# Transport attention: the division of the output and the residual add go from VectorE to GpSimd, the statistics four slots later

### What does this kernel compute?

```python
def _sot(q):
    qn = q / (jnp.linalg.norm(q, axis=-1, keepdims=True) + 1e-08)
    C = jnp.where(eye, DIAG_VAL, 1.0 - jnp.einsum('bhnd,bhmd->bhnm', qn, qn))
    log_K = -C / OT_REG
    for _ in range(SINKHORN_ITERS):          # 10
        log_u = log_marg - jax.nn.logsumexp(log_K + log_v[..., None, :], axis=-1)
        log_v = log_marg - jax.nn.logsumexp(log_K + log_u[..., :, None], axis=-2)
    z = jnp.exp(log_u[..., :, None] + log_K + log_v[..., None, :])
    z = z / jnp.max(z, axis=(-2, -1), keepdims=True)
    return jnp.where(eye, 1.0, z)
...
attn = jax.nn.softmax(_sot(q) * scale, axis=-1)
out = jnp.einsum('bhnm,bhmd->bhnd', attn, v)
out = out.transpose(0, 2, 1, 3).reshape(B, N, C)
out = jnp.einsum('bnc,oc->bno', out, w_proj) + b_proj
```

### Which lines change?

The multiplication by the reciprocals (`divide_rows`) and the residual add (`add_rows`) become GpSimd operations. In each stage GpSimd's order is: divide for `done`, mask and split the kernels of `pre`, add for `done`. VectorE keeps the reciprocals and the bias add; its statistics stand in slot 17 instead of 13 and wait for GpSimd's add. VectorE also waits for the last division before it overwrites `l1_o`.

```diff
-            for g in range(L1_GROUPS):
-                kernel_lo(2 * g)
-                first_x(g)
-                kernel_lo(2 * g + 1)
+            def divide_rows(g):
+                pool.wait_ge(sem("t_rec"), g + 1)
+                if g > 0:
+                    pool.wait_ge(*after("t_oturned", g))
+                nc.gpsimd.tensor_tensor(l1_on.rearrange("p (k d) -> p k d", d=HD),
+                                        l1_o.rearrange("p (k d) -> p k d", d=HD + 1)[:, :, 0:HD],
+                                        l1_rec.unsqueeze(2).to_broadcast([P, 2 * HEADS, HD]),
+                                        ALU.mult).then_inc(sem("t_on"), 1)
+
+            def add_rows(g):
+                pool.wait_ge(*after("t_out", g + 1))
+                rows = hs[:, 2 * g:2 * g + 2, :]
+                nc.gpsimd.tensor_tensor(rows, rows, l1_t1, ALU.add).then_inc(sem("t_added"), 1)
+
+            for stage in range(-1, L1_GROUPS + 3):
+                pre, done = group(stage + 1), group(stage - 3)
+                if done is not None:
+                    divide_rows(done)
+                if pre is not None:
+                    kernel_lo(2 * pre)
+                    first_x(pre)
+                    kernel_lo(2 * pre + 1)
+                if done is not None:
+                    add_rows(done)
@@ vector
             def normalize_o(g):
                 dve.wait_ge(*after("t_pv", g + 1))
+                if g > 0:
+                    dve.wait_ge(*after("t_on", g))
                 link(nc.vector.scalar_tensor_tensor(
                     out=l1_o, in0=l1_vx[:, 2 * g:2 * g + 2].rearrange("p s h d -> p (s h d)"),
                     scalar=float(np.exp(SCALE) - 1.0), in1=ps[1][:, 2, 0:2 * HEADS * (HD + 1)],
                     op0=ALU.mult, op1=ALU.add))
                 o = l1_o.rearrange("p (k d) -> p k d", d=HD + 1)
-                link(nc.vector.reciprocal(l1_rec, o[:, :, HD]))
-                nc.vector.tensor_tensor(l1_on.rearrange("p (k d) -> p k d", d=HD), o[:, :, 0:HD],
-                                        l1_rec.unsqueeze(2).to_broadcast([P, 2 * HEADS, HD]),
-                                        ALU.mult).then_inc(sem("t_on"), 1)
+                nc.vector.reciprocal(l1_rec, o[:, :, HD]).then_inc(sem("t_rec"), 1)
 
             def l1_out(g):
-                rows = hs[:, 2 * g:2 * g + 2, :]
                 dve.wait_ge(*after("t_proj", g + 1))
                 nc.vector.tensor_tensor(l1_t1, ps[1][:, 2, 0:2 * C].rearrange("p (s c) -> p s c", s=2),
                                         const("l1_pb").unsqueeze(1).to_broadcast([P, 2, C]),
                                         ALU.add).then_inc(sem("t_out"), 1)
-                dve.wait_ge(*after("t_out", g + 1))
-                link(nc.vector.tensor_tensor(rows, rows, l1_t1, ALU.add))
+
+            def l1_stats(g):
+                dve.wait_ge(sem("t_added"), g + 1)
                 for t in range(2 * g, 2 * g + 2):
                     nc.vector.bn_stats(allstats[:, t, :], hs[:, t, :]).then_inc(sem("n5_mv"), 1)
@@ slots of VectorE, done
                         if p == 13:
                             l1_out(done)
+                        if p == 17:
+                            l1_stats(done)
```

### What did one profiled run look like?

One profiled execution on the slowest core, in us unless ns is written; L12 is line 12 of the kernel. 1 busy time (PEld: TensorE's weight loads), 2 busy tenths in 40 slices (PEclk: granted clock), 3 DMA queues, 4 the chain that ended last, 5 costly groups with the idle time before them and its releaser, 6 DMA issues.

```text
span 1388.4 us, 41363 instructions
## 1 busy us (share of the span) xinstructions
PE 1074.2 (77%) x17997; PEld 849.5 (61%) x18016; DVE 823.3 (59%) x2086; ACT 498.0 (36%) x1062; POOL 239.7 (17%) x249
## 2 busy tenths in 40 slices
PE   6999999988999996629999508379988898863350
PEld 3666666656777775526777307378888888752130
DVE  4555565545777666524444337246777877647686
ACT  2444444444566643223444204312344321241220
POOL 3300000335000000270000271333333330000000
PEclk9999999999999998559999858569888989655565
DMA  7400000222100000231111120000000000000001
GB/s 241 133 25 25 25 25 25 77 60 83 53 2 2 2 2 12 72 112 47 49 53 53 45 73 0 1 3 4 4 4 4 4 4 4 3 1 0 0 0 45
DMA packets 33351, 47.83 MB, mean 34 GB/s; under 512 B 5187, under 2 KB 26134, under 8 KB 33046
## 3 DMA queue, kind: packets, MB, share of 16 engines
q1 hardware_dynamic: 30102, 38.89, 9.6%
q0 software_dynamic: 3072, 6.30, 1.5%
HBM read 32.76 MB, written 12.41 MB: 33 GB/s over the span
## 4 chain that ended last, share of the span: by engine, by line
PE 58%; DVE 20%; ACT 7%; POOL 6%; issue 4%; SPq 3%; DMA 1%; ACTq 0%; DVEq 0%; POOLq 0%
PE ps L1218 9%; PE ps L783 6%; PE ps L1095 4%; PE ps L1120 4%; PE ps L890 3%; PE ps L788 3%; POOL rows_dram L696 2%; PE ps L1003 2%; PE ps L981 2%; POOL big L704 2%; PE ps L804 2%; PE ps L1268 2%; PE ps L959 2%; PE ps L1106 2%; PE ps L908 2%
## 5 line engine op out<-in xcount | busy, mean ns | idle before, releaser
L1218 PE MATMUL ps<-big 128*128 128x32 bf16 x7680 | 215.2, 180 | 41.5 <-DVE big L2069 26.4
L1218 PEld LDWEIGHTS ps<-big 128*128 128x128 bf16 x7680 | 205.7, 99 | 51.7 <-DVE big L2069 29.8
L783 PE MATMUL ps<-big,consts 128*128 128x512 f32 x192 | 99.4, 644 | 11.1 <-DVE consts L1659 10.5
L1700 DVE TENSOR_REDUCE big<-ps 128x6 bf16<-128x1536 f32 x32 | 56.2, 1757 | 77.9 <-PE ps L804 77.9
L2057 DVE TENSOR_REDUCE big<-ps 128x24 f32<-128x48 f32 x160 | 32.8, 205 | 104.2 <-PE ps L1218 103.0
L717 POOL TENSOR_SCALAR_AFFINE_SELECT big<-big 128x1536 f32<-128x1536 f32 (+1 forms) x32 | 49.8, 1579 | 207.6 <-ACT big L1599 207.6
L1613 ACT ACTIVATE big<-big 128x128 f32<-128x128 f32 x192 | 56.9, 387 | 59.7 <-DVE big L2098 59.7
L1599 ACT ACTIVATE big<-ps,neg_reg 128x1536 bf16<-128x1536 f32 (+1 forms) x32 | 47.5, 1537 | 76.3 <-PE ps L1203 76.3
L1550 ACT ACTIVATE big<-ps 128x512 f32<-128x512 f32 x78 | 34.2, 488 | 106.3 <-PE ps L1095 106.3
L1822 DVE TENSOR_REDUCE big<-ps 128x12 bf16<-128x1536 f32 x32 | 56.2, 1757 | 23.0 <-PE ps L959 22.7
L2000 DVE TENSOR_REDUCE big<-ps 128x192 f32<-128x384 f32 x39 | 21.8, 558 | 80.0 <-PE ps L1120 80.0
(11 more groups left out here) (364 smaller groups left out, 2309.7 us busy)
## 6 DMA issues: line engine op xcount, KB each, us to landing
big<-x_dram SPq DMA_DIRECT2D x16, 384.0 KB, 3.4
rows_dram<-big SPq DMA_DIRECT2D x1, 3744.0 KB, 12.6
big<-rows_dram SPq DMA_DIRECT2D x39, 96.0 KB, 2.0
results_dram<-big SPq DMA_DIRECT2D x39, 96.0 KB, 1.6
big<-w_dram SPq DMA_DIRECT2D x12, 288.0 KB, 3.7
big<-w_dram SPq DMA_DIRECT2D x16, 192.0 KB, 4.0
consts<-packed_dram SPq DMA_DIRECT2D x1, 2443.0 KB, 11.0
big<-w_dram SPq DMA_DIRECT2D x4, 576.0 KB, 6.6
```

Source lines behind the costliest of these rows:

```text
L783: last = nc.tensor.matmul(o, qk_weights(w, c, j), xT[:, c, :], start=(c == 0), stop=(c == 1))
L1218: last = nc.tensor.matmul(sums_wide(g, k), kernel_part(i, part)[:, at:at + P], x, start=(part == 0), stop=(part == 1), skip_group_check=True)
L1700: nc.vector.tensor_reduce(f_mx[u % 2].rearrange("p (r n) -> p r n", r=GROUPS)[:, :, 0:2], ps[0][:, 0:3, :].rearrange("p r (a k) -> p r a k ...
```

### What were the times without the change?

| what | before |
|---|---|
| median of 3 runs | 1393.4 us (1390.5 to 1394.91) |
| profiled execution, its own time | 1390.13 us |
| profiled execution, span in the profile | 1388.4 us |
| PE busy | 1074.2 us (77%) |
| DVE busy | 823.3 us (59%) |
| ACT busy | 498.0 us (36%) |
| POOL busy | 239.7 us (17%) |
| chain that ended last | PE 58%, DVE 20%, ACT 7%, POOL 6% |

### Did it help?

The kernel needs nearly the same time, 0.43% less.

| | before | after |
|---|---|---|
| median | 1393.38 us (1390.5 to 1394.91, 6 runs) | 1387.55 us (1386.03 to 1388.75, 6 runs) |
| ratio | | 0.9957, 95% interval 0.9944 to 0.997 |
| profiled execution, its own time | 1390.13 us | 1388.75 us |

What follows compares the result with a forecast made beforehand. VectorE was taken to set the pace in slots 5 to 14 of the transport attention. Terms of -1 us (four stages), -4.3 us (next three) and +1 us (last) sum to -4.3 us: 1389.0 us, range 1383.5 to 1396.0.

Steps and rivals of the forecast that it cites:

- stages 3 to 6 were said to save only 1 us: Four stages where GpSimd first masks and splits the next kernels: VectorE's wait gives back nearly all, 4 x 0.25 = 1 us saved.
- the 0.56 us taken: Transport attention: the divide leaving VectorE saves it 0.56 us per group, part of about 2.6 us.
- The wait for GpSimd in slot 17: Stages 3 to 6: VectorE waits from about 1065.7 for GpSimd's 0.8 us add, done by 1067.4; next slot near 1068.0, against 1068.24.
- The three stages with a free GpSimd: Next three stages: 1.74 us leaves VectorE's path, statistics mostly hide in waits; savings 1.2, 1.5 and 1.6, together 4.3 us.
- The serial last stage: Last stage: serial chain, GpSimd operations of 0.8 us against VectorE's 0.56, plus hand-overs: 1 us longer.
- The hand-overs: Last stage: passing work between VectorE and GpSimd was estimated at 0.25 us each, within the +1 us.
- The stated way to the other side: Four stages: VectorE stretches GpSimd's add, a slot late; stalls of about 1.6 us starve TensorE: 1400 us; chance of slower 0.14.

### Why the time came within the range, and which step failed

The main cause of the 5.8 us is TensorE's clock. Before, VectorE had the normalization of the output in slot 5 and kept TensorE waiting behind it (0.21 and 0.69 us in stage 4, where TensorE was busy 2.11 of 3 us); TensorE's granted clock fell to 0.50, 1.2 GHz, for some 6 us, and the transposes and gram products of slot 9 took 2.74 us in place of 1.57 us. That happened in three of the four stages in which the next group's kernels are made. With the division on GpSimd it happened in none. Small products that keep TensorE busy in just these waits, with the division left on VectorE, made the kernel 5.3 us faster (ratio 0.9962), and in the trace all but 0.1 us of what stages 3 to 6 gained by them lies in the three with the fall; the division moved alone made it 6.6 us faster (ratio 0.9953).

- **The total.** Forecast were 4.3 us, measured 5.8 us (4 to 8), and the time, 1387.55 us, lies 1.5 us from the forecast of 1389.0. That it came so near is partly luck: one term of the sum was 3.4 us too small, another 1.25 us too large, and the main cause was in none of them.
- **The step that failed: stages 3 to 6 were said to save only 1 us,** as VectorE, said to run without gaps in slots 5 to 14 and to set the pace, would give nearly all back in slot 17. They saved 4.4 us in the trace; with the change made for these groups alone the kernel was 5.4 us faster (ratio 0.9961). The term counted VectorE's operations at the durations of the trace before and left out that the same TensorE work had run at half clock there. The lines were in sight: four transposes of 128 columns took 1.07 us in slot 9, the granted clock of that stretch was 0.50, and VectorE stood 1.24 us for TensorE ahead of slot 10. The saving of VectorE by the division itself was also smaller than the 0.56 us taken, 0.27 us by slot 6 of stage 4, as TensorE then became the later one.
- **The wait for GpSimd in slot 17 was foreseen; where the stage stood by then was not.** The forecast was a wait of 1.7 us (1065.7 to 1067.4 in the times of the trace before), measured 1.25 us. The add took 1.01 us, not 0.8. But the gram products ended earlier at the full clock, so GpSimd's split ended 1.8 us sooner after the start of slot 5 than before (forecast 0.5 us), and slot 18 began 25.18 us after slot 5 in place of 26.68 us: 1.5 us less, where the forecast had 0.25 us. The division moved alone reaches slot 18 at 25.22 us, though the full change had been 2.2 us ahead of it in slot 14. So in that stage the moved add gave all of its gain back, as the forecast said of the whole change.
- **What the wait costs was larger than the forecast implied.** With the statistics in slot 19, behind the end of GpSimd's add, the kernel took 1375.8 us, 17.4 us less than before (ratio 0.9875) where the change as made gained 5.8 us. About half of what stages 3 to 6 gain by it, 5.2 of 9.8 us, lies in stage 6, where with the statistics in slot 17 TensorE's clock had fallen behind the wait and stayed at 1.2 GHz for 16 us and more.
- **The three stages with a free GpSimd.** Forecast 4.3 us, 3.05 us in the trace; why they saved less stays open. With the change made for the last four groups alone, the measured ratio of 0.9983 (0.9964 to 1.0003) fits both this and the forecast.
- **The serial last stage.** Forecast 1 us longer, measured 0.8 us, by two misses that nearly cancel. The two operations took 0.84 and 0.99 us on GpSimd in place of 0.56 us each on VectorE, 0.71 us more (forecast 0.48). The hand-overs were taken at 0.25 us each, a term that no run shows; the trace after has 0.04 to 0.08 us from the end of one engine's operation to the start of the other's, about 0.1 us more in all.
- **The stated way to the other side,** an add stretched by VectorE and late by a slot, did not come: it took 1.01 us in stages with a busy VectorE and 0.99 us in the last one.

The Trainium skill, "TensorE: Matmul & The Clock Gate", Part 1, says that TensorE's clock has two states, 1.2 and 2.4 GHz, set by how busy the engine has recently been. The traces here agree: the granted clock was 0.50 behind slot 8 of stage 4 before, where TensorE had been busy 2.11 of 3 us, and 1.00 there with the waits filled by small products, where it had been busy 2.91 of 3 us.

Left open is why the clock fell in some stages and not in others with the same slots before it. With the division on VectorE it fell behind slot 8 in 8 of the 12 stages 3 to 6 of three profiled kernels; with the division on GpSimd, in 0 of 16 of four, although TensorE still waited 0.68 us there in stage 4 and was busy only 2.32 of 3 us.

### What carries over to other kernels?

Where two engines hand work to and fro, look at the granted clock by stretches of a few us, not of a slice of the page: two waits of TensorE of 0.21 and 0.69 us were followed here by work that took 1.17 us longer, and an independent way to test this is to fill the waits with small products. Work that is moved to an idle engine is done only when that engine's own queue lets it: place the consumer in the slot in which the result is there (slot 19 in place of 17 was worth some 11 us here, by the two ratios), since an in-order engine that waits holds up everything behind it (VectorE stood 1.25 us in slot 17, and TensorE then 1.44 us for VectorE).

### What of the hardware was not expected

- VectorE's add with two operands in SBUF is held up beside GpSimd: on 128x384 it took 1.38 us in stage 4 beside GpSimd's mask (1.38 to 1.50 us in stages 3 to 6) and 0.56 us with GpSimd idle (stages 7 to 10). The Trainium skill, "SBUF — State Buffer", section "SBUF: two separate sides", describes a port pair that VectorE (in an operation with two SBUF inputs) and GpSimd hold in turn for a whole instruction; a wait of 0.82 us for the mask and then 0.56 us for the add itself would fit this, though the trace does not show the port. With the add moved away GpSimd's two masks in a row took 3.06 us, where they had taken 3.37 us beside VectorE's add:

```profile
1060.45 3.37 POOL L717 TENSOR_SCALAR_AFFINE_SELECT big<-big 128x1536 f32<-128x1536 f32 x2
```

- Some of these kernels also varied less from run to run. Over 12 runs each, the times spread by 5.1 us with the division alone moved and by 5.4 us with the small products in TensorE's waits, but by 9.3 us with only the add moved and by 8.9 us with the change made for the last four groups alone. That the falls of the clock behind slot 8, which do not come in every stage, make the spread is only argued, and one run speaks against it: with the change made for the first four groups, in whose trace that fall is gone, it was 9.5 us.
